# Expert stage: routing weights read back from DRAM as broadcast rows in place of a spreading matmul, and two copies of u

### What does this kernel compute?

```python
logits = x @ gate_w.T
scores = jax.nn.sigmoid(logits) + gate_bias
...
topk_w, topk_i = lax.top_k(masked_scores, K)
topk_w = topk_w / (topk_w.sum(axis=-1, keepdims=True) + 1e-08)
comb = jnp.zeros((T, E), x.dtype).at[jnp.arange(T)[:, None], topk_i].add(topk_w)
h = jax.nn.silu(jnp.einsum('th,eih->eti', x, eg_w)) * jnp.einsum('th,eih->eti', x, eu_w)
routed = jnp.einsum('eti,ehi,te->th', h, ed_w, comb)
return (shared + routed).reshape(B, S, H)
```

### What does the change do?

TensorE no longer spreads the routing weights. The weights, turned once (in bank 3, at step 10), are stored to DRAM as 64 rows of 512, and each step's two rows are loaded back, each as a broadcast to 64 partitions, into one of four buffers. VectorE multiplies the hidden values by that buffer. The split of the weights into a high and a low part goes with the matmul. There are two copies of u in SBUF and two banks for it in place of one; 14 hidden buffers in place of 8; the multiplication by the weights comes eleven steps after the projections instead of five, and the down projection twelve instead of six. The later chunks of the up weights are loaded between these loads.

```diff
@@ -28,8 +28,9 @@
...
 E, G, TG, TK = 64, 8, 4, 6
-NHID = 8
+NHID = 14
 WUCH = 8
+NC = 4
 NJ = 1 + E // 2
@@ -165,8 +166,8 @@
...
         sg = piece(2, S)
-        su = piece(S)
-        hid = piece(NHID, S)
+        hid_a = piece(8, S)
+        crow = piece(NC, S)
         sc = piece(NT, E)
@@ -175,8 +176,7 @@
...
         comb = piece(NT, E)
-        cs = piece(NT, P)
-        combT = piece(S, dt=F32R)
+        combT = head_words[0:E, WORKR - S:WORKR]
 
@@ -195,6 +195,9 @@
...
         pT2 = piece(S, dt=F32R, lane="B")
+        su = piece(2, S, lane="B")
+        hid_b = piece(NHID - 8, S, lane="B")
+        hid = [hid_a[:, i, :] for i in range(8)] + [hid_b[:, i, :] for i in range(NHID - 8)]
 
@@ -214,6 +217,7 @@
...
         bc_rows = nc.dram_tensor("bc_rows", (2 * DS, S), F32, kind="Internal").ap()
+        c_rows = nc.dram_tensor("c_rows", (E, S), F32, kind="Internal").ap()
         flat = "p a b -> p (a b)"
@@ -335,7 +339,7 @@
...
             s_made max_done exp_done rinv_done pt_made pt_kept pv_made o_kept spread_o o_done wo_made
-            x0_used lg_made lg_exp comb_turned comb_ask combT_done g_made u_made silu_done u_kept act1_done c_made hid_done down_made
+            x0_used lg_made lg_exp comb_turned comb_ask combT_done c_stored c_in0 c_in1 c_in2 c_in3 g_made u_made silu_done u_kept act1_done hid_done down_made
             xz_made xin_done sz_done conv_done u_done xp_made bc_done dt_made xs_done sp_exp sp_w1 sp_ln delta_done
@@ -346,7 +350,7 @@
...
         SUMMED = 42
-        LC, LD = 5, 6
+        TURN, LW, LD = 10, 11, 12
         B0 = 3
@@ -365,6 +369,9 @@
...
                 return bk[(4, 6, 4, 6, 5)[g]]
+
+            def up_bank(j):
+                return bk[(2, 4)[j % 2]]
 
@@ -449,9 +456,29 @@
...
                                     sp.dma_start(x0[:, :, :], x_next.rearrange("o (t p) d -> (o p) t d", p=P)).then_inc(sem["x_in_"], 16)
-                        for c in range(2, -(-NJ // WUCH)):
-                            sp.wait_ge(sem["wu_low_in"], 16 * c)
-                            load_wu(c)
+
+                        def load_c(j):
+
+                            if j > NC:
+                                sp.wait_ge(sem["hid_done"], j - NC)
+                            k = (j - 1) % NC
+                            for h in range(2):
+                                row = 2 * (j - 1) + h
+                                sp.dma_start(crow[DK * h:DK * h + DK, k, :], c_rows[row:row + 1, :].broadcast_to([DK, S]))\
+                                    .then_inc(sem[f"c_in{k}"], 16)
+
+                        sp.wait_ge(sem["combT_done"], 1)
+                        sp.dma_start(c_rows, combT).then_inc(sem["c_stored"], 16)
+                        sp.wait_ge(sem["c_stored"], 16)
+                        for j in range(1, NC + 1):
+                            load_c(j)
+                        for t in range(TURN, NJ + LD):
+                            c = t // WUCH + 1
+                            if t % WUCH == 0 and 2 <= c < -(-NJ // WUCH) or t == TURN:
+                                sp.wait_ge(sem["wu_low_in"], 16 * c)
+                                load_wu(c)
+                            if NC < t - LW + NC < NJ:
+                                load_c(t - LW + NC)
                     if B:
@@ -565,6 +592,8 @@
...
                             pe.wait_ge(sem["relu_done"], j)
+                        if j == 1 and A:
+                            pe.wait_ge(sem["combT_done"], 1)
                         mm3(bk[3][:, :], w1_h[:, c], w1_l[:, c], laneB.xT_h[:, :], laneB.xT_l[:, :]).then_inc(sem["up2_made"], 1)
@@ -747,7 +776,7 @@
...
                             pe.wait_ge(sem["wd_in_"], 16 * (j // WCH + 1))
-                        mm(bk[6][:, :], wd[:, j, :], hid[:, j % NHID, :], start=(j == 0), stop=(j == NJ - 1)).then_inc(sem["down_made"], 1)
+                        mm(bk[6][:, :], wd[:, j, :], hid[j % NHID], start=(j == 0), stop=(j == NJ - 1)).then_inc(sem["down_made"], 1)
 
@@ -756,33 +785,29 @@
...
                         mm3(bk[j % 2][:, :], wg_h[:, c], wg_l[:, c], laneA.xT_h[:, :], laneA.xT_l[:, :]).then_inc(sem["g_made"], 1)
-                        if j:
-                            pe.wait_ge(sem["u_kept"], j)
+                        if j == 1:
+                            pe.wait_ge(sem["lg_exp"], 1)
+                        if j >= 2:
+                            pe.wait_ge(sem["u_kept"], j - 1)
                         if j % WUCH == 0:
...
                         lo = slice(j % WUCH * P, (j % WUCH + 1) * P)
-                        mm3(bk[2][:, :], wu_h[:, c], wu_l[:, j // WUCH % 2, lo], laneA.xT_h[:, :], laneA.xT_l[:, :]).then_inc(sem["u_made"], 1)
-
-                    def weights(j):
-
-                        if j == 1:
-                            pe.wait_ge(sem["comb_ask"], 1)
-                            for t in range(NT):
-                                last = nc.tensor.transpose(bk[4][:, t * P:(t + 1) * P], cs[:, t, :], ident)
-                            last.then_inc(sem["comb_turned"], 1)
-                            pe.wait_ge(sem["combT_done"], 1)
-                        else:
-                            pe.wait_ge(sem["hid_done"], j - 1)
-                        g, el = divmod(2 * (j - 1), 16)
-                        rows = slice(32 * g, 32 * g + 32)
-                        mm(bk[4][:, :], sel_r[rows, 64 * el:64 * el + P], combT[rows, :], start=True, stop=True,
-                           tile_position=(32 * g, 0)).then_inc(sem["c_made"], 1)
+                        mm3(up_bank(j), wu_h[:, c], wu_l[:, j // WUCH % 2, lo], laneA.xT_h[:, :], laneA.xT_l[:, :]).then_inc(sem["u_made"], 1)
+
+                    def turn_weights():
+
+                        pe.wait_ge(sem["comb_ask"], 1)
+                        if B:
+                            pe.wait_ge(sem["relu_done"], 1)
+                        for t in range(NT):
+                            last = nc.tensor.transpose(bk[3][0:E, t * P:(t + 1) * P], comb[:, t, :], ident)
+                        last.then_inc(sem["comb_turned"], 1)
 
...
                             gate_up(t)
-                        if 1 <= t - LC < NJ:
-                            weights(t - LC)
+                        if t == TURN:
+                            turn_weights()
                         if 0 <= t - LD < NJ:
@@ -985,10 +1010,8 @@
...
                             ac(sg[:, j % 2, :], bk[j % 2][:, :], ACT.Silu).then_inc(sem["silu_done"], 1)
-                            if j >= 1:
-                                act.wait_ge(sem["act1_done"], j)
                             act.wait_ge(sem["u_made"], j + 1)
-                            ac(su, bk[2][:, :], ACT.Copy).then_inc(sem["u_kept"], 1)
+                            ac(su[:, j % 2, :], up_bank(j), ACT.Copy).then_inc(sem["u_kept"], 1)
                         step_b(j - B0)
@@ -1280,25 +1303,18 @@
...
                         link(V.reciprocal(csum, csum))
-                        link(V.tensor_tensor(comb, comb, csum.rearrange("p (a o) -> p a o", o=1).broadcast_to([P, NT, E]), ALU.mult))
-                        for t in range(NT):
-                            c4 = cs[:, t, :].rearrange("p (g h e) -> p g h e", h=2, e=16)
-                            ins = V.tensor_copy(c4[:, :, 0, :].bitcast(F32R), comb[:, t, :].rearrange("p (g e) -> p g e", e=16))
-                        link(ins)
-                        for t in range(NT):
-                            c4 = cs[:, t, :].rearrange("p (g h e) -> p g h e", h=2, e=16)
-                            ins = V.tensor_tensor(c4[:, :, 1, :], comb[:, t, :].rearrange("p (g e) -> p g e", e=16), c4[:, :, 0, :], ALU.subtract)
-                        ins.then_inc(sem["comb_ask"], 1)
+                        V.tensor_tensor(comb, comb, csum.rearrange("p (a o) -> p a o", o=1).broadcast_to([P, NT, E]), ALU.mult)\
+                            .then_inc(sem["comb_ask"], 1)
+
+                    def keep_weights():
+                        dve.wait_ge(sem["comb_turned"], 1)
+                        V.tensor_copy(combT, bk[3][0:E, :]).then_inc(sem["combT_done"], 1)
 
...
 
-                        if j == 1:
-                            dve.wait_ge(sem["comb_turned"], 1)
-                            V.tensor_copy(combT, bk[4][:, :]).then_inc(sem["combT_done"], 1)
                         dve.wait_ge(sem["act1_done"], j + 1)
-                        dve.wait_ge(sem["c_made"], j)
-                        V.tensor_tensor(hid[:, j % NHID, :], hid[:, j % NHID, :], bk[4][:, :], ALU.mult).then_inc(sem["hid_done"], 1)
-
+                        dve.wait_ge(sem[f"c_in{(j - 1) % NC}"], 32 * ((j - 1) // NC + 1))
+                        V.tensor_tensor(hid[j % NHID], hid[j % NHID], crow[:, (j - 1) % NC, :], ALU.mult).then_inc(sem["hid_done"], 1)
 
@@ -1349,8 +1365,10 @@
...
                     for j in range(NJ + LD):
-                        if A and 1 <= j - LC < NJ:
-                            weighted(j - LC)
```

(6 more changed lines are left out.)

### Where does the old version spend its time?

How to read it: one execution, slowest core, us unless ns; L and a number is a source line. 1 busy time by engine, 2 the same in 40 slices (tenths; PEclk the granted TensorE clock), 3 DMA queues, 4 the chain that set the end, 5 groups by cost and what they waited for, 6 DMA issues and landing times. The chain is left out here.

```text
span 2762.8 us, 30732 instructions
## 1 busy us (share of the span) xinstructions
PE 2289.2 (83%) x10272; PEld 1317.1 (48%) x10272; DVE 1687.7 (61%) x3074; ACT 1184.1 (43%) x2512; POOL 941.9 (34%) x717
## 2 busy tenths in 40 slices
PE   2979888897888888798887978889887988879475
PEld 1645554554445455455454545454554554545212
DVE  3523588536865379645885368743786457853494
ACT  3534454334544365343653445433553435534320
POOL 0204244241533325232352325333252433523150
PEclk9989999899999999999999999999899999989755
DMA  7111044202422024310442014320253103420160
GB/s 296 39 51 48 31 146 137 82 13 67 160 88 90 21 89 161 106 33 29 130 149 94 13 56 156 103 89 15 87 161 101 47 28 122 154 87 16 36 200 17
DMA packets 108943, 245.23 MB, mean 89 GB/s; under 512 B 11488, under 2 KB 20704, under 8 KB 107872
## 3 DMA queue, kind: packets, MB, share of 16 engines
q1 hardware_dynamic: 108768, 243.05, 26.9%
HBM read 231.87 MB, written 11.14 MB: 88 GB/s over the span
## 5 line engine op out<-in xcount | busy, mean ns | idle before, releaser
L1417 POOL TENSOR_TENSOR work<-work 128x512 f32<-128x512 f32 x264 | 338.7, 1283 | 516.2 <-ACT work L991 487.6
L1300 DVE TENSOR_TENSOR work<-work,bank 128x512 f32<-128x512 f32 x256 | 176.1, 688 | 458.1 <-PE bank L778 458.1
L909 ACT ACTIVATE work<-score_banks,work 128x128 f32<-128x128 f32 (+3 forms) x512 | 264.3, 526 | 423.1 <-DVE work L1197 422.9
L525 PE MATMUL bank<-work_b,ident_r 128*128 128x512 f32 x512 | 314.9, 700 | 109.2 <-DVE work_b L1112 107.9
L1104 DVE TENSOR_TENSOR_SCAN work_b<-work_b 128x512 f32<-128x512 f32 x256 | 366.1, 1430 | 54.7 <-POOL work_b L1383 37.7
L1383 POOL TENSOR_TENSOR work_b<-work_b 128x512 f32<-128x512 f32 x176 | 229.3, 1303 | 301.1 <-DVE work_b L1104 221.4
L987 ACT ACTIVATE work<-score_banks 128x512 f32<-128x512 f32 x264 | 157.9, 598 | 334.4 <-PE score_banks L469 332.5
L750 PE MATMUL bank<-work 128*128 128x512 f32 x528 | 297.8, 649 | 0.0
L1197 DVE TENSOR_REDUCE work<-score_banks 128x2 f32<-128x256 f32 (+3 forms) x256 | 204.0, 817 | 106.2 <-PE score_banks L639 105.7
L636 PE MATMUL score_banks<-work 64*128 64x128 f32 (+3 forms) x1024 | 215.7, 500 | 13.6 <-POOL work L1392 9.9
L469 PE MATMUL score_banks<-xT_h_a,workr 128*128 128x512 f32 x552 | 227.0, 411 | 0.0
(11 more groups left out here) (227 smaller groups left out, 4143.7 us busy)
## 6 DMA issues: line engine op xcount, KB each, us to landing
work_b<-bc_rows SPq DMA_DIRECT2D x352, 256.0 KB, 3.6
headr<-bc_rows SPq DMA_DIRECT2D x160, 256.0 KB, 3.5
workr<-wqk_split SPq DMA_DIRECT2D x64, 512.0 KB, 4.9
workr<-wg_low SPq DMA_DIRECT2D x24, 704.0 KB, 4.4
work<-in_wd SPq DMA_DIRECT2D x24, 704.0 KB, 4.1
workr<-wu_low SPq DMA_DIRECT2D x32, 512.0 KB, 3.7
wqk_split<-workr SPq DMA_DIRECT2D x16, 256.0 KB, 10.6
work<-in_wg SPq DMA_DIRECT2D x1, 2112.0 KB, 17.3
```

Of the source, the lines that this page charges most:

```text
L525: mm(bk[7][:, :], ident, hc[:, m % 2, :], start=(m % DS == 0), stop=(m % DS == DS - 1))\
L909: ac(prob[:, p % 2, j, PROB_OFF[qb]:PROB_OFF[qb] + N], score_part(p, qb, j), ACT.Exp, bias=nmax[:, c:c + 1], accum_out=rsum[:, p % 2, c:c ...
L1417: Q.tensor_tensor(hid[:, j % NHID, :], sg[:, j % 2, :], su, ALU.mult).then_inc(sem["act1_done"], 1)
```

### What were the times without the change?

| | before |
|---|---|
| time, median of 3 runs (lowest to highest) | 2764.73 us (2762.92 to 2765.58) |
| profiled execution: time, span | 2764.53 us, 2762.8 us |
| PE (TensorE matmul) busy | 2289.2 us, 83% |
| PEld (weight load) busy | 1317.1 us, 48% |
| DVE (VectorE) busy | 1687.7 us, 61% |
| ACT (ScalarE) busy | 1184.1 us, 43% |
| POOL (GpSimd) busy | 941.9 us, 34% |
| granted TensorE clock, mean | 0.923 |
| DMA, HBM read and written | 231.87 MB, 11.14 MB |

### What did the forecast say?

The prediction took TensorE to bound the expert stage, with another chain pacing its beginning. From 2764.7 us it took 108 (matmul), 5 (tail) and 24 (early steps), and added 16 (stall): 2644 us, range 2615 to 2695.

### What happened to the run time?

The edit saved 5.2% of the run time.

The changed kernel took 2618.32 us (median of 4 runs, 2616.18 to 2624.57), the kernel before 2763.82 us beside it (4 runs): a ratio of 0.9478, 95% interval 0.946 to 0.9497, or 145 us less. The prediction was 2644 us with a range of 2615 to 2695.

The account below looks back on a forecast made before the run.

Parts of the forecast that it names:

- TensorE as the bound: Expert stage of a turn: late steps follow one another without a gap on TensorE, 2.87 us each, so TensorE sets the pace.
- The size of the matmul: Spreading matmul between up and down projection: removal saves 0.42 us in each of 256 steps, 108 us.
- The early steps: Beginning of the stage: two copies of u let GpSimd's gates go at nearly 1.3 us, not 2.07; 24 us saved.
- A stall for the first weights: Before the second down projection: the first weights need a store and a load, 2 us a turn, 16 us back.
- The tail: End of the expert stage: 0.64 us of idle time a turn behind VectorE goes, 5 us in all.
- The loss from colliding loads: Loads collide with weight streams and GpSimd's gates: hidden products every 3.3 us instead of 2.87, about 2875 us; chance of slower 0.05.

### Why was the prediction right, and where its sizes were off?

The main cause of the 145 us is the spreading matmul that left TensorE, the engine that bounds the expert stage. With this matmul alone taken out of the kernel before, for all but the first pair of experts, the kernel took 2618.27 us, a ratio of 0.949 (0.9451 to 0.9529) to the kernel before, beside 0.9478 (0.946 to 0.9497) for the whole change. With it put back into the changed kernel, its result unused, the kernel took 2726.73 us, a ratio of 0.9896: 116 us of the gain were gone. The rest of the change gains at the start of a stage about what it loses at its end.

- **TensorE as the bound: right.** The forecast read from back-to-back steps that TensorE's work sets the pace. The late step went from 2.87 to 2.25 us with the matmul's removal alone, and without any of the new buffers.
- **The size of the matmul: too small.** The forecast took 0.42 us a step, the distance from the matmul's start to the next start: 256 x 0.42 = 108 us. The step lost 0.62 us. In the trace before, the matmul starts 0.32 us after the last projection matmul, where 0.23 us is the usual pitch; the down projection behind it gets its weights only when it starts; and the gate projection behind that starts 0.56 us later, where it is 0.45 us after the change. A stand-in of 128 rows at the same place in the changed kernel, with the same columns, made the step 2.49 us (2651.49 us in all); the old one of 32 rows made it 2.86 us. So a 32-row matmul in a dense run of 128-row ones cost 0.37 us a step beyond the matmul's own pitch. In turn 2 I estimate 27 x 0.62 + 5 x 0.42 = 18.8 us from this, or 151 us in eight turns. TensorE: Matmul & The Clock Gate, Part 3, "The mechanism", in the Trainium skill says that a weight load overlaps matmuls in flight only when its row group differs, or when it goes to the background weight buffer. Here the loads started 0.23 us ahead of their matmuls within the run of 128-row matmuls, and the load of 32 rows did not; the price is the measured 2.86 against 2.49 us.
- **The early steps: right, and nearly right in size.** The forecast gave 3 us a turn for the second copy of u. GpSimd's gates went from 2.07 to 1.38 us apart, and the first seven steps of turn 2 from 14.75 to 11.28 us, 3.5 us less. With one copy of u put back into the changed kernel the time was 2677.36 us, 65 us more: there this chain paces about twice as many steps.
- **A stall for the first weights: too large.** The forecast had 2 us a turn before the second down projection; TensorE waited 0.68 us there in turn 2, and 7.7 us in all eight turns.
- **The tail: missed.** The forecast counted only the 0.64 us of waiting that would go. In the changed kernel TensorE waits 4.2 us in the tail of turn 2, 29 us in eight turns. Twelve down projections are left after the last step with projections, VectorE is held up by the next sequence's norm (1.81 us of TensorE's idle time), and then it waits for one load after another. With the weights' rows loaded for the first four pairs only, the kernel took 2590.33 us, 29 us less than the changed kernel: the tail of turn 2 went from 17.5 to 13.4 us, with the norm's wait still in it, since the down projections then follow one another without a gap, and the steady step did not change.

The sum for turn 2 in these terms: the matmul 18.8 us, the old wait 0.6 us, the early steps 3.5 us and a fall of the clock that the kernel before had there 1.6 us (see the last section) gained, the tail's waits 4.2 us and the start 0.7 us given back: 19.6 us. Measured are 19.4 us, from the first gate matmul (515.60, then 505.00) to the end of the last down projection (629.61, then 599.61). Some smaller terms are not in this sum, such as a wait of 0.78 us for the turned weights that went.

So the mechanism was right, and the total is in part luck: the matmul was dearer than forecast by some 43 us in eight turns and the stall cheaper by 8 us, while the waits in the tail, which the forecast did not have, took 29 us back. The time came out 26 us below the forecast, near the low end of the range. The loss from colliding loads, the forecast's strongest way to a slower time, did not come: with the loads the late step is 2.25 us, as without them.

### What carries over to other kernels?

In a stage that TensorE bounds, price a small matmul by the whole step, from one repeat to the next, with and without it, and not by the distance to the next start: look at the weight loads' row for loads that begin only with their matmul. Where a broadcast on TensorE can be made by loads that land in the slack, the steady step gains; but look at the tail, where the steps no longer hide the loads, and at what else the waiting engine has in its program ahead of its last pieces of work.

### What did the runs show of the hardware?

VectorE's product with both inputs in SBUF is not of constant length. Instructions of VectorE and GpSimd by line (min/median/max ns), the first line of the kernel before, the others of the one after, each from its own answer:

```profile
L1300 DVE TENSOR_TENSOR work<-work,bank x256: 675/689/690, 223.7 to 2575.9; 128x512 f32<-128x512 f32 x128
```

```profile
L1317 DVE TENSOR_TENSOR work<-work x160: 677/693/1793, 232.1 to 2430.1; 128x512 f32<-128x512 f32 x160
```

```profile
L1435 POOL TENSOR_TENSOR work<-work,work_b x168: 1260/1313/1814, 211.8 to 2419.8; 128x512 f32<-128x512 f32 x168
```

With one operand in a PSUM bank it never took over 0.69 us; with both in SBUF it took up to 1.79 us, and GpSimd's gate up to 1.81 us instead of 1.31 us. The mean is 0.98 us in the group shown of the kernel after, and it stayed at 0.94 us when the rows were loaded only once, so the loads are not the main reason. In the tail, from 589.5 us on, where GpSimd has no gate left, each product took 0.69 us. SBUF — State Buffer, "Who interferes with whom", in the Trainium skill says that a VectorE instruction with two SBUF inputs contends with a GpSimd instruction that reads SBUF; these lengths agree with it. It cost no time in the steady step, which was 2.25 us with either product.

The granted TensorE clock is partly at the lower of its two levels (1.2 and 2.4 GHz) when an expert stage begins: in turn 2 it was 0.63 from 515 to 520 us before the change, and 0.68 from 505 to 510 us after it. In three of the eight expert stages of the kernel before it fell once more soon after, and in the other five, which had the same waits, it did not. In turn 2 it was 0.62 from 531.7 to 536.2 us, that is, mostly at the lower level, after steps with 0.4 us of idle time each and a wait of 0.78 us. From the first gate matmul to the end of the last down projection the stages of turns 2 and 4, with this fall, took 114.0 us, and those of turns 3, 5, 6 and 7, without it, 112.4 us: 1.6 us more with it. In the kernel after no stage had a second fall; in turn 2 TensorE was busy 25.0 of the 25 us from 505 us on, and the clock was 1.00 from 510 us to the end of the stage.
